# The last query tile of a two-layer attention kernel worked in halves of its columns

**Trace summary.** The page is one execution under the profiler, slowest core; times in us unless marked ns, Lnnn a source line. Parts: engine busy times, 40 slices in busy tenths (PEclk is TensorE's granted clock), DMA queues, the critical chain, the costliest instruction groups (busy, mean ns, idle before and its releaser), DMA issues.

```text
span 197.0 us, 2894 instructions; the slowest of 8 cores (193.9 to 197.0 us)
## 1 busy us (share of the span) xinstructions
PE 176.5 (90%) x1072; PEld 150.2 (76%) x1072; DVE 134.9 (68%) x219; ACT 108.6 (55%) x195; POOL 28.2 (14%) x58
## 2 busy tenths in 40 slices
PE   0779999999999999999999999978989699699972
PEld 0779999999999899998868578645667477488851
DVE  1165496468757887795466979886879895856542
ACT  5245472557446924944445963778958659345210
POOL 1000000000000000000200460002414424326300
PEclk9969999999999999999999999996579999999999
DMA  5999999999999990000000170000000015015113
GB/s 131 276 305 328 322 349 314 322 287 311 319 299 324 316 290 35 3 0 0 0 3 20 33 213 0 0 5 2 2 0 0 0 53 163 0 53 160 53 53 106
DMA packets 10941, 26.86 MB, mean 136 GB/s; under 512 B 1200, under 2 KB 2352, under 8 KB 10928
## 3 DMA queue, kind: packets, MB, share of 16 engines
q1 hardware_dynamic: 10928, 26.68, 42.8%
HBM read 24.32 MB, written 2.10 MB: 134 GB/s over the span
## 4 chain that ended last, share of the span: by engine, by line
PE 65%; DVE 11%; ACT 9%; DMA 6%; SPq 4%; issue 3%; ACTq 0%; DVEq 0%
PE psum L583 9%; PE psum L585 9%; PE psum L584 9%; PE psum L603 7%; DMA in_ring<-in_xT 6%; PE psum L604 5%; PE psum L605 5%; ACT psum L512 4%; PE psum L810 3%; PE psum L606 3%; PE psum L842 3%; SPq L299 2%; PE psum L634 2%; PE psum L639 2%; DVE xT L1008 2%
## 5 line engine op out<-in xcount | busy, mean ns | idle before, releaser
L603 PE MATMUL psum<-xT 128*128 128x258 f32 x128 | 45.0, 352 | 8.1 <-DVE xT L1005 4.9
L1008 DVE TENSOR_TENSOR xT<-in_ring,xT 128x1024 fp32r<-128x1024 f32 x31 | 37.5, 1223 | 17.9 <-ACT xT L432 17.8
L432 ACT CAST xT<-in_ring 128x1024 fp32r<-128x1024 f32 x31 | 32.3, 1051 | 12.0 <-DMA in_ring<-in_xT 12.0
L604 PE MATMUL psum<-xT 128*128 128x258 f32 x128 | 37.4, 292 | 0.0
L605 PE MATMUL psum<-xT 128*128 128x258 f32 x128 | 37.3, 291 | 0.0
L603 PEld LDWEIGHTS psum<-xT 128*128 128x128 f32 x128 | 25.4, 198 | 8.8 <-issue 4.9
L606 PE MATMUL psum<-xT 128*128 128x130 f32 x128 | 29.5, 230 | 0.0
L372 POOL TENSOR_SCALAR pT<-expT 128x1024 fp32r<-128x1024 f32 x16 | 19.0, 1190 | 49.2 <-ACT expT L531 49.2
L604 PEld LDWEIGHTS psum<-xT 128*128 128x128 f32 x128 | 25.7, 200 | 0.1
L605 PEld LDWEIGHTS psum<-xT 128*128 128x128 f32 x128 | 25.4, 198 | 0.0
L606 PEld LDWEIGHTS psum<-xT 128*128 128x128 f32 x128 | 25.3, 198 | 0.0
(11 more groups left out here) (184 smaller groups left out, 315.1 us busy)
## 6 DMA issues: line engine op xcount, KB each, us to landing
in_ring<-in_xT SPq DMA_DIRECT2D x31, 512.0 KB, 11.5
xl<-in_x SPq DMA_DIRECT2D x8, 512.0 KB, 12.2
xadd<-in_x SPq DMA_DIRECT2D x4, 512.0 KB, 5.0
out_y<-ostage SPq DMA_DIRECT2D x8, 256.0 KB, 2.6
in_ring<-in_xT SPq DMA_DIRECT2D x2, 256.0 KB, 2.9
wgtT<-in_wgtT SPq DMA_DIRECT2D x1, 256.0 KB, 9.6
theta<-theta SPq DMA_DIRECT2D x4, 64.0 KB, 2.0
w1T<-in_w1T SPq DMA_DIRECT2D x1, 192.0 KB, 9.2
```

The lines of the kernel that those rows point to most:

```text
L432: nc.scalar.copy(xT_hi(n), xt_in[:, n % XRING]).then_inc(tr_hi, 1)
L603: nc.tensor.matmul(gram_bank(b, GRAM_C)[:, 0:SYMW], own[:, 0:P], own[:, 0:SYMW], start=first, stop=last)
L604: nc.tensor.matmul(gram_bank(b, GRAM_A)[:, 0:SYMW], low[:, 0:P], own[:, 0:SYMW], start=first, stop=False)
L1008: tt(xT_lo(n), xt_in[:, n % XRING], xT_hi(n), ALU.subtract).then_inc(tr_lo, 1)
```

**Starting point.**

| what | value |
|---|---|
| time, median of 3 runs | 198.46 us (197.66 to 198.48) |
| time of the profiled execution | 198.99 us |
| span of its slowest core, from its first to its last instruction | 197.0 us |
| spans of the 8 cores | 193.9 to 197.0 us |
| busy share of the span: TensorE matmul, weight load, VectorE, ScalarE, GpSimd | 90%, 76%, 68%, 55%, 14% |
| chain that ended last: TensorE, VectorE, ScalarE, DMA | 65%, 11%, 9%, 6% |
| store of an output tile half, 256 KB, from issue to landing, median | 2.6 us |

**Reference program.**

```python
# layer 0, n = 4096 pixels
f = einsum("bni,bim->bnm", theta_x, phi_x) / n
y = einsum("bnm,bmi->bni", f, g_x)
wy = conv1x1(y, w_w, w_b)
x = batch_norm(wy, gamma, beta) + x
# layer 1: N = 4096 queries, M = 1024 pooled keys, 128 value channels
theta = conv1x1(x, theta_w, theta_b)
phi = maxpool2(conv1x1(x, phi_w, phi_b))
g = maxpool2(conv1x1(x, g_w, g_b))
attention = softmax(einsum("nid,ndj->nij", theta, phi), axis=-1)
out = einsum("ncj,nij->nci", g, attention)
out = conv1x1(out, out_w, out_b)
return gamma * out + x
```

**Change tried.** The last of the four query tiles is worked in two halves of 256 columns. Each half of its attention product has a bank of its own (banks 6 and 2), and so has each of the four pairs of column half and channel half of the output (banks 0, 1, 3, 7). Each step of the last tile runs the six products of half 0 and then the six of half 1. ScalarE's copy, VectorE's difference, the output products, the final sums and the stores are then made half by half; there are four stores of 128 KB in place of two of 256 KB. One of the four groups of layer-0 products, that of half 1 and channel half 1, is made behind the last attention product in place of two steps ahead of it. The other tiles are as they were.

```diff
         def g_bank(p):
             return bank("g", p)
 
-        def y_bank(t, m):
-
-            return m if t == NT - 1 else B_Y
+        def column_half(h):
+            return slice(h * CH // 2, (h + 1) * CH // 2)
+
+        def o_half(h):
+
+            return psum[:, (B_O, 2)[h], column_half(h)]
+
+        def y_half(h, m):
+
+            return psum[:, ((0, 1), (3, B_Y))[h][m], column_half(h)]
 
         def pooled(ap):
             return ap.rearrange("p (r i c j) -> p r c i j", i=2, j=2, c=W_IMG // 2)
...
 
             load_xadd(0)
             load_xadd(1)
-            for t in range(NT):
+            for t in range(NT - 1):
                 for m in range(KT):
                     sp.wait_ge(y_ev, KT * t + m + 1)
                     sp.dma_start(out_v[:, m, t * CH:(t + 1) * CH], ostage[:, m]).then_inc(stored[m], 16)
                 if t + 2 < NT:
 
                     load_xadd(t + 2)
+            for h in range(2):
+                for m in range(KT):
+                    sp.wait_ge(y_ev, KT * (NT - 1) + KT * h + m + 1)
+                    sp.dma_start(out_v[:, m, (NT - 1) * CH:][:, column_half(h)], ostage[:, m, column_half(h)]).then_inc(stored[m], 16)
 
             for m in range(KT):
-                sp.wait_ge(stored[m], 16 * NT)
+                sp.wait_ge(stored[m], 16 * (NT + 1))
 
         @block.gpsimd
         def _(pool):
...
 
                     act.wait_ge(y_mm, KT * t)
                 nc.scalar.copy(oh[:], psum[:, B_O]).then_inc(o_hi, 1)
+
+            def attn_hi_last():
+                act.wait_ge(y_mm, KT * (NT - 1))
+                for h in range(2):
+                    act.wait_ge(pv_mm, NS + h)
+                    nc.scalar.copy(oh[:, column_half(h)], o_half(h)).then_inc(o_hi, 1)
 
             def weight_x_hi():
                 act.wait_ge(wx_mm, 1)
...
                 exponent1(e)
             for s in range(NS + LAG + 1):
                 t, q = divmod(s - LAG, TL)
-                if q == 0 and 1 <= t <= NT:
+                if q == 0 and 1 <= t < NT:
                     attn_hi(t - 1)
+                if q == 0 and t == NT:
+                    attn_hi_last()
                 if s < NS:
                     exponent2(s)
                 if s + AHEAD - 1 < NE:
...
                         pe.wait_ge(o_lo, t)
                     else:
                         pe.wait_ge(gt_lo, NC)
+                if t == NT - 1:
+                    attend_last(s, q)
+                    return
                 for jj in range(2):
                     ins = split_product(psum[:, B_O], gT[:, 0, 2 * q + jj], gT[:, 1, 2 * q + jj],
                                         pT[:, s % PRING, 0, jj], pT[:, s % PRING, 1, jj],
                                         q == 0 and jj == 0, q == TL - 1 and jj == 1)
                 ins.then_inc(pv_mm, 1)
 
+            def attend_last(s, q):
+                if q == 0:
+                    pe.wait_ge(ex1, NE)
+                    pe.wait_ge(sh_row, NT)
+                for h in range(2):
+                    for jj in range(2):
+                        ins = split_product(o_half(h), gT[:, 0, 2 * q + jj], gT[:, 1, 2 * q + jj],
+                                            pT[:, s % PRING, 0, jj, column_half(h)], pT[:, s % PRING, 1, jj, column_half(h)],
+                                            q == 0 and jj == 0, q == TL - 1 and jj == 1)
+                    if h == 1 or q == TL - 1:
+                        ins.then_inc(pv_mm, 1)
+
             def x1_part(t, m):
 
                 if t == 0 and m == 0:
                     pe.wait_ge(wx_lo, 1)
                     pe.wait_ge(gt_lo, NC)
-                if t == NT - 1:
-
+                if KT * t + m >= 1:
+
+                    pe.wait_ge(y_ev, KT * t + m)
+                part = slice(m * P, (m + 1) * P)
+                split_product(psum[:, B_Y], wxh[:, part], wxl[:, part], y_t[:, t, 0], y_t[:, t, 1], True, False)
+
+            def x1_last(h, m):
+
+                if (h, m) == (0, 0):
                     pe.wait_ge(ex1, NE)
                     pe.wait_ge(sh_row, NT)
-                elif KT * t + m >= 1:
-
-                    pe.wait_ge(y_ev, KT * t + m)
-                part = slice(m * P, (m + 1) * P)
-                split_product(psum[:, y_bank(t, m)], wxh[:, part], wxl[:, part], y_t[:, t, 0], y_t[:, t, 1], True, False)
+                if (h, m) == (1, 1):
+                    pe.wait_ge(y_ev, KT * (NT - 1))
+                part, cols = slice(m * P, (m + 1) * P), column_half(h)
+                split_product(y_half(h, m), wxh[:, part], wxl[:, part], y_t[:, NT - 1, 0, cols], y_t[:, NT - 1, 1, cols], True, False)
 
             def convolve(t, m):
                 pe.wait_ge(o_lo, t + 1)
                 if t == 0 and m == 0:
                     pe.wait_ge(wo_done, 1)
-                split_product(psum[:, y_bank(t, m)], woh[:, m * P:(m + 1) * P], wol[:, m * P:(m + 1) * P], oh[:], ol[:],
+                split_product(psum[:, B_Y], woh[:, m * P:(m + 1) * P], wol[:, m * P:(m + 1) * P], oh[:], ol[:],
                               False, True).then_inc(y_mm, 1)
+
+            def convolve_last(h):
+                pe.wait_ge(o_lo, NT + h)
+                cols = column_half(h)
+                for m in range(KT):
+                    split_product(y_half(h, m), woh[:, m * P:(m + 1) * P], wol[:, m * P:(m + 1) * P], oh[:, cols], ol[:, cols],
+                                  False, True).then_inc(y_mm, 1)
 
             for i, (kind, p) in enumerate(PROJECTIONS):
                 if i >= BANKS_P:
...
 
                     x1_part(t - 1, 0)
                 if s == NS - 2:
-                    for m in range(KT):
-                        x1_part(NT - 1, m)
+                    for h, m in ((0, 0), (0, 1), (1, 0)):
+                        x1_last(h, m)
                 if LAG <= s < NS + LAG:
                     attend(s - LAG)
+                if s == NS + LAG - 1:
+                    x1_last(1, 1)
                 if shift_of(s) is not None:
                     turn_shift(shift_of(s))
-                if q == 0 and 1 <= t <= NT:
+                if q == 0 and 1 <= t < NT:
                     convolve(t - 1, 0)
-                if q == 1 and 1 <= t <= NT:
-                    if t < NT:
-                        x1_part(t - 1, 1)
+                if q == 1 and 1 <= t < NT:
+                    x1_part(t - 1, 1)
                     convolve(t - 1, 1)
+                if q == 0 and t == NT:
+                    for h in range(2):
+                        convolve_last(h)
 
         @block.vector
         def _(dve):
...
                 if t >= 1:
 
                     dve.wait_ge(stored[m], 16 * t)
-                stt(ostage[:, m], psum[:, y_bank(t, m)], smc(S_FB + m), xadd[:, t % 2, m], ALU.add, ALU.add).then_inc(y_ev, 1)
+                stt(ostage[:, m], psum[:, B_Y], smc(S_FB + m), xadd[:, t % 2, m], ALU.add, ALU.add).then_inc(y_ev, 1)
+
+            def y_out_last(h):
+                cols = column_half(h)
+                for m in range(KT):
+                    dve.wait_ge(y_mm, KT * (NT - 1) + KT * h + m + 1)
+                    if h == 0:
+                        dve.wait_ge(xadd_in[(NT - 1) % 2], 16 * ((NT - 1) // 2 + 1))
+                        dve.wait_ge(stored[m], 16 * (NT - 1))
+                    stt(ostage[:, m, cols], y_half(h, m), smc(S_FB + m), xadd[:, (NT - 1) % 2, m, cols], ALU.add, ALU.add).then_inc(y_ev, 1)
 
             def theta_lo(p):
 
...
             def attn_lo(t):
                 dve.wait_ge(o_hi, t + 1)
                 tt(ol[:], psum[:, B_O], oh[:], ALU.subtract).then_inc(o_lo, 1)
+
+            def attn_lo_last():
+                for h in range(2):
+                    dve.wait_ge(o_hi, NT + h)
+                    cols = column_half(h)
+                    tt(ol[:, cols], o_half(h), oh[:, cols], ALU.subtract).then_inc(o_lo, 1)
 
             for i, (kind, p) in enumerate(PROJECTIONS):
                 if g_at(i - 3) is not None:
...
             split_g(NC - 1)
             for e in range(EARLY, AHEAD):
                 row_max(e)
-            for s in range(NS + LAG + 3):
+            for s in range(NS + LAG + 1):
                 t, q = divmod(s - LAG, TL)
-                if q == 0 and 1 <= t <= NT:
+                if q == 0 and 1 <= t < NT:
                     attn_lo(t - 1)
                 if 1 <= s <= NS:
                     probs_lo(s - 1)
-                if q == 1 and 1 <= t <= NT:
+                if q == 1 and 1 <= t < NT:
                     y_out(t - 1, 0)
-                if q == 2 and 1 <= t <= NT:
+                if q == 2 and 1 <= t < NT:
                     y_out(t - 1, 1)
                 if shift_of(s) is not None:
                     make_shift(shift_of(s))
                 if s + AHEAD < NE:
                     row_max(s + AHEAD)
+            attn_lo_last()
+            for h in range(2):
+                y_out_last(h)
 
 
 def kernel(**inputs):
```

**Predicted.** TensorE was taken to set the pace until 190.10 us, then a chain of engines taking turns. The last sum 1.55 us earlier plus 0.1 to 0.2 from the store gave about 1.7 off 198.46: 196.8 us, range 196.1 to 197.7.

**Outcome.** New time over old: 0.9885, so faster.

The changed kernel takes 196.0 us (median of 10 runs) against 198.47 us before (median of 10 runs): the ratio is 0.9885, with a 95% interval of 0.9856 to 0.9914. It is faster by 2.5 us by the two medians and by 2.3 us by the ratio; the interval of the ratio is 1.7 to 2.9 us.

The account below looks back on a forecast made before the run.

Parts of the forecast that it names:

- Half products cost half: Last tile's 72 half-width matmuls: two of 258 columns start 0.13 us apart against 0.232 at 512, so TensorE's total hardly grows.
- The rival: Last tile: each half product held to its 0.19 us weight load, 5.3 us more, 202 us; slower given 0.04.
- Products moved into a wait: Three half products moved behind the last attention product bring that product's end forward by about 0.35 us, to 189.73.
- VectorE is the limit at the end: After the second difference, near 190.6, four half sums of about 0.44 us end near 192.35, 1.55 us before 193.92.
- the second difference: VectorE's difference for the last tile's second half, behind the second copy, ends near 190.6 us.
- The last store: At the span's end, half the bytes in the last store save perhaps 0.1 to 0.2 us; its latency stays.

**Why the prediction was right, and which term was too small.**

The prediction was a gain of 1.7 us to 196.8 us; the kernel gained 2.5 us, to 196.0 us. The direction and the mechanism were right. The time came out at the very low end of the range that was given (196.1 to 197.7): the median of 196.0 lies 0.1 us below it, while the measured ratio, 0.9885 of the 198.46 us that the prediction started from, makes 196.2 us. One term of the sum was much too small.

- **Main cause.** The end of the kernel was a chain in which ScalarE, VectorE and TensorE took turns behind the last attention product. In halves that chain overlaps the attention products and itself: it takes 2.61 us from the end of the last attention product to the last sum in place of 3.84 us, 1.23 of the 2.14 us by which the tail became shorter. When the first half's copy was held until the second half's attention products were complete, the chain took 3.29 us: 0.68 us of the gain is overlap with the attention products, and the 0.55 us left are put down to the halves overlapping each other.
- **Half products cost half.** The prediction read this from matmuls of 258 columns, 0.13 us apart. In the changed kernel neighbours of 256 columns start 0.11 to 0.12 us apart, half of the 0.23 us at 512 columns. The rival, that each would be held to its weight load of 0.19 us and the kernel end at 202 us, did not occur: the changed kernel keeps TensorE busy in all 10.27 us up to the last attention product, and that stretch is shorter than before, not longer.
- **Products moved into a wait.** Three half products that had stood ahead of the last attention product were moved behind it, into time in which TensorE waits for the split: predicted 0.35 us, and the stretch from the third tile's copy to the end of the last attention product fell by 0.42 us, from 10.69 to 10.27; the 0.07 us beyond the moved work are not accounted for. With nothing halved and all six whole products of that kind moved there, 0.83 us came off where 1.40 us of work had been moved, because the place that they left was a wait too: the first attention product of the tile then waited for VectorE to finish with the bank, 0.48 us, and 0.08 us more went until products followed each other at the old distance. The small move of the change costs nothing at that place, the large one does.
- **VectorE is the limit at the end.** Predicted were four half sums of 0.44 us each, the last ending 1.55 us earlier than before; they took 0.415 us each without a break, and the last ended 1.67 us earlier in the tail. Behind the last attention product the prediction comes to 2.62 us up to the last sum, and 2.61 us were measured. That this fits so closely is partly luck: the second difference ended on time (0.86 us against 0.87), but the first sum waited 0.09 us more, for TensorE's output products of the first half, and the four sums took 0.1 us less than estimated.
- **The last store, the term that was mis-sized.** The prediction gave it 0.1 to 0.2 us, for half the bytes of one store. From the last sum to the end it took 2.68 us in place of 3.15, 0.47 us less; with the two stores of 256 KB put back into the changed kernel it took 3.49 us. The step that was off is that the bytes saved were priced without a rate: 0.1 to 0.2 us for 128 KB would be 650 to 1,300 GB/s, by my estimate. Before, 512 KB moved without a gap at some 350 GB/s for about 1.5 us; at that rate 128 KB take 0.37 us and 256 KB 0.75 us by my estimate. The 0.37 us are most of the 0.47. What the prediction left out is that a store can also wait for the data of the one ahead: two of 256 KB did so by little when the sums ended 0.72 us apart (0.75 less 0.72, about 0.03 us) and by more when they ended 0.41 us apart (about 0.34 us). With four stores of 128 KB, issued as the half sums end, each is nearly through when the data of the next begins. Putting the whole stores back into the changed kernel brings their issues closer together (the sums that release them end 0.41 us apart in place of 0.72), and the stretch becomes longer than before, 3.49 against 3.15 us: 0.34 us more, where the estimate gives 0.31. A fixed latency of one store would not do that.
- **Halving the stores alone is worth little.** With only the final sums and the stores of the kernel before made in halves the tail was 17.59 us against 17.69: the stretch behind the last sum fell by 0.32 us, but four half sums take 1.66 us where two whole ones take 1.44. In the whole change that price is paid too, and the shorter chain ahead outweighs it. The stretch behind the last sum stayed 0.15 us longer than in the whole change, which is not explained.

The three parts add up on the slowest cores: 0.42 + 1.23 + 0.46 = 2.11 us, against 2.14 us in the mean of the eight. The 0.3 us that remain to the 2.5 us of the medians (0.1 us to the 2.3 us of the ratio) lie within the interval (1.7 to 2.9 us). The time ahead of the tail spreads over 3 us from core to core in the kernel before, and it goes in large part with the granted clock: from 132 to 148 us that was 0.68 on the two cores that reached the tail last and 1.00 on the two that reached it first. The two slowest spans that were profiled, 197.0 and 193.8 us, differ by more than the change gives, and no core of the second was granted so little. Nothing that the change does was found there: two kernels with the same program ahead of the tail had two such cores each. The 0.42 us of the moved products was read from the two traces, and that exact move was not run by itself.

For a store from 128 partitions the Trainium skill, "SBUF — State Buffer", section "The DMA setup-cost knee", gives a fixed cost of about 2 us and the bytes at 436 GB/s; my estimate from that is 2.6 us for 256 KB and 2.3 us for 128 KB. The traces show 2.6 us (median of the kernel before's eight stores, 2.4 to 4.3) and 2.0 us (median of the changed kernel's last four, 1.9 to 2.1) from issue to landing, so the first agrees and the second comes out shorter. The same section of the Trainium skill states its rule to join transfers into the largest ones for DMA-bound transfers; here, where the end of the kernel waits for the last bytes, the smaller stores were faster, by 0.81 us in the changed kernel.

**What to carry to other kernels.**

Where the last tile leaves a chain of engines that take turns, work that tile in pieces: if the pieces cost the engines little more than the whole (here 0.11 to 0.12 us for a half product against 0.23), each piece's split, products, sums and store run beside those of the next. Price the last store by its bytes at the rate that the trace shows, and by what is still queued when the last result is ready. Work that was done ahead of such a chain can be moved into its waits, but look first at what it covered where it stood.

**What the runs showed of the hardware that was not expected.**

Two stores of 256 KB released 0.41 us apart ended later behind the last sum (3.49 us) than the same two released 0.72 us apart (3.15 us), at about 350 GB/s in both: the pair, not the latency of one store, set the end. The median store of 128 KB landed 2.0 us after its issue, in rows of 1 KB, and that of 256 KB 2.6 us, in rows of 2 KB; at some 350 GB/s the 128 KB between them would take 0.37 us by my estimate, and why 0.6 us were measured is open.

The clock that TensorE was granted from 132 to 148 us took three values in the traces of the six kernels on eight cores each, 1.00, 0.89 and 0.68, and differed between cores that ran the same program. In the kernel before, the cores with 0.68 reached the copy of the third tile 2.9 to 3.1 us behind those with 1.00, more than the whole change gives.
